# Token tiles of 98, 98 and 77, weights split inside image 0's attention, and new issue orders in a fused attention and spline kernel

## What was changed

The token tiles become 98, 98 and 77: two tiles of image tokens and one of text. The token product has two tiles in place of three, the text is loaded to partitions 0 to 76 of the third tile, and the output leaves in two transfers. Rows and columns past the 77 are filled once (`h_sb`, `probs`), or left out of a product (`keys`). The search for the largest weight is cut into 12 steps, and these, the combination on GpSimd and the scale become steps of image 0's body. Ten of the 14 residues of the weights are computed by GpSimd, four by VectorE. The assumed durations and the hop are other numbers, the places of the repeated body are new, and image 0's body, image 31's and the last one get lists of places of their own.

```diff
-TT = 91
-NT = N // TT
+TT = N_IMG // 2
+NI = 2
+NT = 3
+TOKENS = (TT, TT, N_TXT)
...
-HOP = 0.16
+HOP = 0.08
...
+LOW_BY = tuple("dve" if n % 3 == 2 else "pool" for n in range(N_PIECE))
 N_WEXP = 6
+N_WMAX = 12
...
-            add("pe", ("pair", w), 0.72 if len(us) == 2 else 0.6, 0.82 if len(us) == 2 else 0.75, *first)
-            add("dve", ("bias", w), 2.55 if len(us) == 2 else 0.95, 2.55 if len(us) == 2 else 1.0, ("pe", ("pair", w)),
+            add("pe", ("pair", w), 0.62 if len(us) == 2 else 0.46, 0.72 if len(us) == 2 else 0.56, *first)
+            add("dve", ("bias", w), 2.42 if len(us) == 2 else 0.85, 2.18 if len(us) == 2 else 0.9, ("pe", ("pair", w)),
...
-        for n in range(NT):
-            add("pe", ("tok", n), 2.0, 2.1, ("dve", ("tok", n - 2)) if n >= 2 else None,
-                ("act", ("hidden", HB - 1)) if has_back else None)
-            add("dve", ("tok", n), 0.3, 0.35, ("pe", ("tok", n)), ("pool", ("hb", 0)) if has_front else None)
-        add("dve", ("ln", 0), 1.4, 1.45, *[("dve", ("tok", m)) for m in range(NT)])
+        for n in range(NI):
+            add("pe", ("tok", n), 2.04, 2.14, ("act", ("hidden", HB - 1)) if has_back else None)
+            add("dve", ("tok", n), 0.27, 0.34, ("pe", ("tok", n)), ("pool", ("hb", 0)) if has_front else None)
...
     if has_split:
+        for n in range(N_WMAX):
+            add("dve", ("wmax", n), 1.9, 2.0)
+        add("pool", ("wall", 0), 4.0, 4.0, ("dve", ("wmax", N_WMAX - 1)))
+        add("dve", ("wexp", 0), 1.3, 1.4, ("pool", ("wall", 0)))
         for n in range(N_PIECE):
-            add("act", ("split", n), 3.6, 3.6, ("dve", ("split", n - 2)) if n >= 2 else None)
-            add("dve", ("split", n), 2.2, 2.2, ("act", ("split", n)))
+            add("act", ("split", n), 3.6, 3.6, (LOW_BY[n - 2], ("split", n - 2)) if n >= 2 else ("dve", ("wexp", 0)))
+            add(LOW_BY[n], ("split", n), 2.2 if LOW_BY[n] == "dve" else 4.5, 2.2 if LOW_BY[n] == "dve" else 4.5,
+                ("act", ("split", n)))
...
-                first = [("dve", ("split", N_PIECE - 1))]
+                first = [(LOW_BY[n], ("split", n)) for n in range(N_PIECE - 2, N_PIECE)]
...
     "pe": {
-        "pair": (1, 6, 13, 19, 26, 33, 38, 43, 50, 56, 64, 72, 78, 85),
-        "pT": (4, 9, 12, 18, 21, 23, 25, 30, 32, 39, 42, 45, 47, 49, 57, 59, 63, 66, 68, 71, 75, 79, 82, 86, 88, 91),
-        "pv": (17, 27, 40, 51, 52, 61, 73, 84, 93, 94),
-        "rT": (90, 96),
-        "proj": (99, 100, 101),
-        "zT": (110, 111, 112),
-        "tok": (53, 54, 55),
-        "yT": (92, 95, 98),
-        "q": (102, 103),
-        "k": (104, 105),
-        "v": (120, 126, 127),
-        "half": (2, 5, 8, 11, 15, 20, 24, 29),
-        "slot": (3, 7, 10, 14, 16, 22, 28, 31, 41, 44, 46, 48, 58, 60, 62, 65, 67, 69, 70, 74, 76, 77, 80, 81, 83,
-            87, 89, 97, 106, 107, 108, 109, 113, 114, 115, 116, 117, 118, 119, 121, 122, 123, 124, 125),
-        "early": (34, 35, 36, 37),
+        "pair": (1, 6, 11, 19, 26, 32, 37, 42, 49, 55, 61, 68, 74, 80),
+        "pT": (8, 13, 15, 17, 20, 23, 28, 31, 38, 40, 43, 45, 47, 52, 54, 56, 58, 60, 62, 67, 69, 75, 79, 84, 87, 91),
+        "pv": (18, 27, 41, 50, 51, 59, 66, 81, 92, 93),
+        "rT": (85, 90),
+        "proj": (96, 97, 98),
+        "zT": (105, 106, 107),
+        "tok": (53, 57),
...
+FIRST = {
+    "dve": {
+        "bias": (3, 7, 12, 15, 17, 18, 20, 22, 24, 25, 30, 31, 33, 34),
+        "rs": (32, 37),
+        "rT": (36, 38),
+        "proj": (39, 40, 42),
+        "ln": (43, 27),
+        "lnb": (44, 29),
+        "tok": (21, 26),
+        "qs": (41, 48),
+        "wmax": (0, 1, 2, 4, 5, 6, 8, 9, 10, 11, 13, 14),
+        "wexp": (16,),
+        "split": (19, 23, 28, 35),
...
+    "act": {
+        "scores": (0, 2, 3, 5, 7, 9, 12, 13, 17, 18, 21, 24, 26, 30, 32, 36, 37, 42, 43, 48, 51, 53, 54, 58, 62, 64),
+        "pT": (1, 4, 6, 8, 10, 11, 14, 15, 20, 23, 27, 29, 33, 35, 39, 41, 45, 47, 50, 55, 57, 60, 61, 63, 65, 67),
...
+LAST = {
...
+END = {
...
+def placed(table, *parts):
+
+
+    if not table:
+        return plan_body(*parts)
...
-        probs = sb("probs", [P, S_BUF, N])
+        probs = sb("probs", [P, S_BUF, NT * TT])
...
+        def wait_low(eng, n):
+
+            eng.wait_ge(s_wlo[LOW_BY[n]], LOW_BY[:n + 1].count(LOW_BY[n]))
+
+        def split_low(eng, n):
+
+            _, src, parts = pieces[n]
+            eng.wait_ge(s_whi, n + 1)
+            st = stage(n, src)
+            for part, hi, lo in parts:
+                op = eng.tensor_tensor(lo, st[:, :, part], hi, ALU.subtract)
+            op.then_inc(s_wlo[LOW_BY[n]], 1)
...
         def cols(t):
-            return slice(TT * t, TT * t + TT)
+            return slice(TT * t, TT * t + TOKENS[t])
 
         whole = (True, True, True, False, True)
-        plans = {which: plan_body(*which) for which in (
-            (True, False, False, False, False), (True, True, False, True, False), (True, True, True, False, False),
-            (False, True, True, False, True), (False, False, True, False, True), (False, False, False, False, True))}
-        plans[whole] = placed(*whole)
+        plans = {}
+        for table, which in ((None, (True, False, False, False, False)), (FIRST, (True, True, False, True, False)),
+                             (PLACE, whole), (LAST, (False, True, True, False, True)),
+                             (END, (False, False, True, False, True)), (None, (False, False, False, False, True))):
+            plans[which] = placed(table, *which)
+        plans[True, True, True, False, False] = [k for k in plans[whole] if k[1][0] != "res"]
...
-            if start:
-                start()
...
-                eng.dma_start(h_sb[TT - N_TXT:TT, 2, :], txt[i]).then_inc(s_txt, 16)
+                eng.dma_start(h_sb[0:N_TXT, 2, :], txt[i]).then_inc(s_txt, 16)
 
             load(0)
+            eng.wait_ge(s_pad, 2)
             load_txt(0)
-            eng.dma_start(w1_32[:, :, :], w1).then_inc(s_wffn, 16)
-            eng.dma_start(w2_32[:, :, :], w2).then_inc(s_wffn, 16)
-            eng.wait_ge(s_tok, NT)
+            eng.dma_start(w1_32[:, :, :], w1).then_inc(s_wffn[0], 16)
+            eng.dma_start(w2_32[:, :, :], w2).then_inc(s_wffn[1], 16)
+            eng.wait_ge(s_tok, NI)
...
-                    eng.dma_start(out[i - 1].rearrange("(t p) c -> p t c", p=TT), hres[:, :, :]).then_inc(s_out, 16)
+                    eng.dma_start(out[i - 1][0:N_IMG].rearrange("(t p) c -> p t c", p=TT),
+                                  hres[:, 0:NI, :]).then_inc(s_out, 16)
+                    eng.dma_start(out[i - 1][N_IMG:N], hres[0:N_TXT, 2, :]).then_inc(s_out, 16)
...
-                    n = TT if t < 2 else N_IMG - 2 * TT
                     if t == 0:
                         eng.wait_ge(s_x, 16 * (i + 1))
                         wait(eng, s_hid, (i - 1) * HB)
-                    elif t == 2:
-                        eng.wait_ge(s_toke, i * NT + 1)
                     for c in range(KP):
-                        mm = nc.tensor.matmul(tok_ps[t % 2][0:n, :], x_sb[:, c, TT * t:TT * t + n], tokw_sb[:, c, :],
+                        mm = nc.tensor.matmul(tok_ps[t], x_sb[:, c, cols(t)], tokw_sb[:, c, :],
                                               start=(c == 0), stop=(c == KP - 1))
...
-                        mm = nc.tensor.transpose(pt[0:TT, P * jb:P * jb + m], probs[0:m, u % S_BUF, cols(jb)],
+                        mm = nc.tensor.transpose(pt[0:TT, P * jb:P * jb + m], probs[0:m, u % S_BUF, TT * jb:TT * jb + TT],
...
-                    for jb in range(3):
+                    for jb in range(NT):
+                        keys = TOKENS[jb]
                         if y < 4:
                             ti, par = divmod(y, 2)
                             for pair, u in enumerate(us):
                                 mm = nc.tensor.matmul(po[32 * pair:32 * pair + 32, SKIP + P * ti:SKIP + P * ti + P],
-                                                      v[:, jb, HG * g + 2 * pair + par, :],
-                                                      pT[:, u % PT_BUF, P * jb:P * jb + P],
+                                                      v[0:keys, jb, HG * g + 2 * pair + par, :],
+                                                      pT[0:keys, u % PT_BUF, P * jb:P * jb + P],
...
+            def weights():
+                for n in range(N_PIECE - 2, N_PIECE):
+                    wait_low(eng, n)
+
+            run("pe", eng, front, back, between=weights)
...
+                    if t == 0:
+                        eng.wait_ge(s_wexp, N_WEXP)
+                    elif t >= 2:
+                        wait_low(eng, t - 2)
...
+                    split_low(ve, t)
+                elif kind == "wmax":
+                    layer, part = divmod(t, N_WMAX // 2)
+                    w = (w1_32, w2_32)[layer]
+                    n = w.shape[1] // (N_WMAX // 2)
+                    a = n * part
+                    if part == 0:
```

(154 more changed lines are left out.)

173 lines of the change are left out of this document (84 added, 89 removed).

## The computation

```python
h = einsum('bnd,hd->bnh', patchify(x, 16), W) + b        # (32, 196, 192)
h = concatenate([h, txt], axis=1)                        # (32, 273, 192)
y = layernorm(h)
q, k, v = (y @ qkv_w.T) split in 12 heads;  q = q * 16 ** -0.5
bias[i, j] = (q @ rpe_w)[i, bucket[i, j]]                # 16 x 16 grid, 17 tokens ahead of it
h = h + softmax(q @ k.T + bias) @ v @ proj_w.T + proj_b
y = layernorm(h)
for w in (w1, w2):                                       # (512, 192, 16), (192, 512, 16)
    basis = cubic_bspline(y, 16 control points on [-4, 4])
    y = einsum('ndk,odk->no', basis, w)
h = h + y
```

## Baseline

| | |
|---|---|
| median of 3 runs | 4008.36 us (4008.21 to 4009.64) |
| profiled execution | 4007.28 us, span 4005.5 us, clock 0.978 |
| TensorE busy | 3856.1 us (96%) |
| VectorE busy | 3221.7 us (80%) |
| ScalarE busy | 2033.4 us (51%) |
| GpSimd busy | 205.1 us (5%) |

### One profiled run, no edit

The page is one execution under the profiler, slowest core; times in us unless marked ns, Lnnn a source line. Parts: engine busy times, 40 slices in busy tenths (PEclk is TensorE's granted clock), DMA queues, the critical chain, the costliest instruction groups (busy, mean ns, idle before and its releaser), DMA issues. The chain is left out here.

```text
span 4005.5 us, 114106 instructions
## 1 busy us (share of the span) xinstructions
PE 3856.1 (96%) x42464; PEld 2977.8 (74%) x42464; DVE 3221.7 (80%) x7785; ACT 2033.4 (51%) x4837; POOL 205.1 (5%) x133
## 2 busy tenths in 40 slices
PE   3699999999999999999999999999999999999998
PEld 2477777777777777777777777777777777777776
DVE  5677878888878888878888878888878888878876
ACT  3545545555545555445555445555545555444542
POOL 0000000000000000000000000000000000000000
PEclk6599999999999999999999999999999999999999
DMA  4000000000000000000000000000000000000000
GB/s 162 1 8 10 11 5 11 9 9 11 10 5 11 10 8 11 10 5 11 10 8 11 11 5 11 10 8 11 11 5 11 10 8 11 11 5 11 4 2 5
DMA packets 18666, 49.62 MB, mean 12 GB/s; under 512 B 1818, under 2 KB 13552, under 8 KB 17872
## 3 DMA queue, kind: packets, MB, share of 16 engines
q1 hardware_dynamic: 18128, 42.11, 3.1%
HBM read 35.39 MB, written 6.71 MB: 11 GB/s over the span
## 5 line engine op out<-in xcount | busy, mean ns | idle before, releaser
L867 PE MATMUL pf<-basis,w_sb 128*128 128x273 f16 x9216 | 1209.9, 285 | 18.6 <-DVE basis L1212 17.5
L877 PE MATMUL pf<-basis,w_sb 128*64 128x273 f16 x16384 | 1172.9, 287 | 10.5 <-DVE basis L1217 10.4
L867 PEld LDWEIGHTS pf<-basis,w_sb 128*128 128x128 f16 x9216 | 867.4, 97 | 322.3 <-issue 57.4
L877 PEld LDWEIGHTS pf<-basis,w_sb 128*64 128x64 f16 x16384 | 898.6, 109 | 165.2 <-DVE basis L1217 43.1
L966 ACT ACTIVATE pT_sb<-pt 91x384 f32<-91x384 f32 (+1 forms) x832 | 397.3, 478 | 706.2 <-PE pt L789 694.5
L1217 DVE SCALAR_TENSOR_TENSOR basis<-idx,val 128x546 f32<-128x546 f16 x1024 | 704.0, 721 | 57.6 <-PE pf L881 53.2
L1104 DVE SCALAR_TENSOR_TENSOR ps<-masks,ps 128x176 f32<-128x176 f16 (+1 forms) x1536 | 491.3, 388 | 301.1 <-PE ps L776 297.8
L955 ACT ACTIVATE probs<-ps,nmax 128x273 f32<-128x273 f32 (+1 forms) x832 | 396.1, 480 | 560.9 <-DVE nmax L1115 542.1
L789 PE MATMUL pt<-ident,probs 128*91 128x128 f32 (+1 forms) x2496 | 445.9, 289 | 29.2 <-ACT pT_sb L966 19.2
L789 PEld LDWEIGHTS pt<-ident,probs 128*91 128x91 f32 (+1 forms) x2496 | 313.7, 162 | 155.6 <-issue 117.1
L1115 DVE TENSOR_REDUCE nmax<-ps 128x1 f32<-128x273 f32 (+1 forms) x832 | 328.6, 433 | 2.2
(11 more groups left out here) (113 smaller groups left out, 3769.6 us busy)
## 6 DMA issues: line engine op xcount, KB each, us to landing
x_sb<-xT SPq DMA_DIRECT2D x32, 588.0 KB, 3.7
w_sb<-w SPq DMA_DIRECT2D x2, 6144.0 KB, 26.5
out<-hres SPq DMA_DIRECT2D x32, 204.8 KB
h_sb<-txt SPq DMA_DIRECT2D x32, 57.8 KB
tokw_sb<-tok_w SPq DMA_DIRECT2D x1, 576.0 KB
wqkv_sb<-wqkv SPq DMA_DIRECT2D x1, 432.0 KB
masks<-mask_in SPq DMA_DIRECT2D x1, 160.0 KB
wproj_sb<-wproj SPq DMA_DIRECT2D x1, 144.0 KB
```

Of the source, the lines that this page charges most:

```text
L867: mm = nc.tensor.matmul(pf[b][:, 0:N], w, x, start=(c == 0 and n_ == 0), stop=(c == 23 and n_ == 2))
L877: nc.tensor.matmul(pf[m][side, 0:N], w[:, side], x, start=first_mm, stop=last_mm)
```

## A guess before measuring

The prediction took TensorE, busy 992.42 of 1000 us, to set the repeated body's time: 4008 - 64 (third token tile) - 22 (start) - 10 (end) + 3 (new waits) = 3915 us, range 3890 to 3942.

## Measured

The kernel now needs 4.2% less time.

The changed kernel took 3840.32 us (median of 4 runs, 3839.62 to 3842.24) against 4008.28 us of the kernel before on the same chip: a ratio of 0.9581, 95% interval 0.9564 to 0.9598. The move was in the direction that had been forecast.

A forecast was written before the change was run, and what follows sets the result against it.

The forecast's parts named there:

- That what leaves TensorE leaves the time: Repeated body: TensorE sets the time, so work taken off it there comes off the end; about 64 us.
- the third token tile: Token product: with two tiles of 98 its 12 matmuls per image disappear, 2.1 us each image, about 64 us over 30.
- That a new loop order brings nothing, 3 us lost: Repeated body: with 0.8% idle the new order can regain little; 3 us counted as lost to new waits.
- The start: Weight load and reductions: image 0's attention run meanwhile, ten residues on GpSimd; 22 us gained of 40 VectorE no longer blocks.
- The end: From 3800 us on: orders made for these bodies may close 10 us of TensorE's 23.5 us of gaps.
- The rival in the prediction: Repeated body: new order makes TensorE wait 4 us more per image, 120 us in all, about 4035 us; slower given 0.03.
- the transposes of probs: Attention: weights grow from 91 to 98 columns, moving side stays at 128, so they should cost the same.

## Afterwards

### Why the prediction was wrong

The main cause of the 168 us is the new order of the steps in the repeated body, on two image tiles of 98 that allow it. With the new tiles and the old order the kernel took 3969.1 us, 38 us less than before, and only about 7 of these lie in the repeated body; with the new order as well it took 3840.3 us, 168 us less. The period of the repeated body is 119.86 us before, 119.60 with the new tiles in the old order and 115.30 with both. The new order on the old tiles, with the third token product right behind the second, took 4058.6 us, 52 us more than before: placed so, the order pays only with two image tiles.

**That what leaves TensorE leaves the time: failed.** The prediction argued from 99% busy that TensorE alone sets the loop, and took 64 us off for the third token tile (2.1 us in each of 30 images). The tile did leave: with the old order TensorE's busy time fell from 118.9 to 116.8 us per image, but its idle time rose from 0.9 to 2.8 us, and 0.26 us per image was won. The token product stands where VectorE and ScalarE, neither with a gap at that time, prepare the first basis of the second spline layer; three tiles filled that time, and with two TensorE waits 0.54 us for ScalarE to be done with earlier scores and 1.34 us for the basis, for which VectorE waits 0.56 us on ScalarE. Two more runs say the same of the changed kernel: with half of the token product left out the period is 116.14 us, with half of the q and k products left out 115.33 us, against 115.30 us, although TensorE's busy time fell by 1.3 and 1.5 us. Why the first of the two became slower, and not only no faster, is open. A share of 99% was the sign of an order packed tight for these durations, not of an engine that bounds alone: before and after both show it, at periods 4.6 us apart. The Trainium skill's "Perfetto Trace Analysis", section "Identifying the Most-Contended Engine", warns that the busy share of matmuls is not a good measure of how close TensorE is to its limit, and asks for the achieved share of the peak rate and the busy share of weight loads instead; the trace agrees, for the matmul share stayed at 99.2% while the share of weight loads went from 77.1% to 80.1%.

**That a new loop order brings nothing, 3 us lost: failed, and it is the term that was mis-sized.** With the tiles at 98, the new places took the period from 119.60 to 115.30 us, 4.3 us per image or some 125 us in 29 bodies. About 2.0 us are waits (idle 2.8 to 0.9 us) and about 2.3 us are busy time (116.8 to 114.4 us). The prediction read the 0.8% of idle time as all that an order could win, though the idle time that the order had to win back was that which the missing tile opens. In an image of the changed kernel two short waits of TensorE are left:

```profile
1025.63 0.51 PE L937 MATMUL pt<-ident,probs 128*98 128x128 f32 x3 [0.39 <-ACT pT_sb L1122]
...
1042.18 1.17 PE L1027 MATMUL pf<-basis,w_sb 128*64 128x273 f16 x16 [0.26 <-DVE basis L1386]
```

Busy time has a part that depends on the order as well: TensorE's list changes between float16 and float32 products 62 times per image in the old order and 44 times in the new one. By rows of a run in which the v products stood apart, a change costs about 0.13 us, which would make 18 x 0.13 = 2.3 us. The run with the new order on the old tiles, with 1.4 us less busy time per image at full clock for the same 18 changes, gives 0.08 us for one. So the changes are between 1.4 and 2.3 of the 2.3 us; that they are the whole of it is not shown. The prediction's 64 - 3 = 61 us for the loop was measured as about 132 us.

**The start: near.** The forecast had counted 22 us for running part of image 0's attention during the load and search of the weights, and for moving residues to GpSimd. The first load of patches (x_sb) in the loop is issued 27.8 us earlier (260.1 to 232.3 us), but the kernel before takes 4.4 us of this back in its short first interval (115.5 us where all its later ones are 119.8 to 119.9), so the start brings about 24 us. The rows of the kernel after, for w_sb, that answer to those of before:

```profile
L1017 PE MATMUL pf<-basis,w_sb x288: 281/284/433, 174.2 to 223.8; 128*128 128x273 f16 x144
```

```profile
L1100 ACT ACTIVATE val<-w_sb,wscale x14: 1562/1580/1998, 72.7 to 146.5; 128x1536 f32<-128x1536 f32 x8, 128x2048 f32<-128x2048 f32 x6
L1243 DVE TENSOR_REDUCE wpart<-w_sb x12: 2143/2271/2943, 29.1 to 63.9; 128x1 f32<-128x2048 f32 x6, 128x1 f32<-128x1920 f32 x5, 128x1 f32<-128x2688 f32 x1
```

ScalarE's splits start 5.1 us later than before (72.7 against 67.6 us) and the last one 19.5 us later (146.5 against 127.0 us), but the attention is ahead by then, and the first product of image 0's first spline layer starts at 174.2 instead of 190.5 us, 16.3 us earlier. The rest, 11.5 us, comes in image 1's body, where from this product to the first issue it takes 69.6 us before and 58.1 us after; in the repeated body the same stretch takes 56.3 and 55.8 us, so it is not the loop's gain. Image 1's body has the loop's new order in place of one made by the scheduler, and the granted clock is higher (0.95 before, 1.00 after, from 190 to 240 us); these were not taken apart. The lists of places written for image 0's body, image 31's and the last one are not the reason: without them the first issue is at 227.3 us, 5 us earlier still.

**The end: right.** The forecast had counted 10 us from orders made for the last bodies. Behind the last issue of x_sb in the loop 15.1 us were gained, 4.6 us of them the loop's own, so between 10 and 11. Without the lists written for these bodies and image 0's 9.2 us of this are lost again.

That the loop came out faster, as forecast, was luck: the 64 us for the tile were 0.26 us per image or about 8 us in all when the order was kept, and the order, counted as 3 us lost, brought some 125 us. The rival in the prediction, new waits of 4 us per image through the new order, did not come: the idle time is 0.9 us per image before and after.

What stays open is which chain of engines holds the loop at 115.3 us now. The two runs with less work on TensorE (half of the token product, half of the q and k products) show that it isn't TensorE's sum; their waits are mostly for probs, pT_sb, oT and q from ScalarE and for the basis from VectorE, each under 0.9 us.

### What to carry to other kernels

In a loop in which several engines run fixed lists, a busy share of 99% doesn't say that work taken off this engine shortens the loop: look at what the next wait behind that work would be, and whether another engine is without a gap there. If durations change, make the order anew, and price the order by itself with the old list on the new work. When an order is made, count how often it changes between kinds of product, since part of the busy time can be saved there too.

### What the runs showed of the hardware

- A change between float16 and float32 products on TensorE costs about 0.1 us, in rows that show no idle time: 0.13 us by the rows of a v product that stood alone (0.81 us in place of 0.65 us, and 0.23 us in place of 0.12 us for the pair ahead of it), 0.08 us by 1.4 us less busy time for 18 changes fewer.
- The float32 weight loads of the transposes of probs (which the prediction let cost the same) became shorter when they grew from 91 to 98 columns, from 158 to 127 ns, in the old order as in the new one. The view by shape, weight loads, 1000 to 2000 us, of the kernel before and of the old order with the new tiles (busy us, mean ns, idle us before):

```profile
L789 PEld LDWEIGHTS pt<-ident,probs 128*91 128x91 f32 x582 | 71.9, 158 | 31.1 <-issue 21.9 <-ACT probs L955 4.8
```

```profile
L937 PEld LDWEIGHTS pt<-ident,probs 128*98 128x98 f32 x600 | 64.6, 127 | 32.3 <-issue 20.3 <-ACT probs L1111 7.0
```

  The Trainium skill's "TensorE: Matmul & The Clock Gate", section "LDWEIGHTS (loading the stationary operand)", lets the load's time grow with its columns (columns divided by 1.2, in ns, which gives an estimate of 76 and 82 ns). The measured loads take longer than that and go the other way here, and the measurement decides; the loads of the token product do grow, from 159 ns for 91 columns to 165 ns for 98. Why the transposes differ was not tried; the row of probs also became even in length (273 to 294 values).
- Short waits can be followed by a fall of TensorE's granted clock. In the run with the v products apart, waits of 0.99 and 0.60 us within 3 us, behind a full stretch at 2.4 GHz, were followed by a fall to 1.2 GHz for part of the next 48 matmuls (7.57 us in place of 6.06), in each image from 1233 us on, and not in the image before, whose two waits were 0.98 and 0.61 us. In the run with the new order on the old tiles, one wait of 2.34 us was followed by 12 matmuls in 3.34 us in one image, and in 2.12 us in the image before, behind a wait of the same length. Putting steps apart cost the clock as well as the wait.
- A residue of 128 x 2048 values took GpSimd at most 4.08 us and VectorE at most 2.29 us.
